# One reciprocal and one scaling of the exponentials per graph, in place of one per half graph, in a four-layer graph attention kernel

## Chip, cores and metric

The kernel runs on the 8 cores of one Trainium2 chip. Each core has 8 of the 64 graphs and no core talks to another. The metric is the device time of the slowest core, in microseconds (us); lower is better.

## What is computed

`x` holds 64 graphs of 128 nodes with 256 features, `adj` their 128x128 adjacencies. Four layers follow on each other:

```python
# layer 0: 8 heads of 32 features, then a layer norm
q, k, v = x @ Wq.T + bq, x @ Wk.T + bk, x @ Wv.T + bv
attn = softmax(q @ k.T / sqrt(32) + log(clip(adj, 1e-8)))      # per head, 128 x 128
x = layer_norm(x + (attn @ v) @ Wo.T + bo) * gamma + beta
# layers 1 and 3: one head, logits from two scalars of each node, masked by adj
f = x @ fc + b
x = x + softmax(leaky_relu(fq + fk.T + (1 - adj) * -1e9)) @ f
# layer 2: 8 heads like layer 0, logits + a_i + c_j + log(adj + 1e-9), no projection and no norm
x = x + attn @ v
```

## The kernel before

All of a core's data stay in its SBUF. The work is cut into items: an item is one pair of graphs in one attention layer, so items 0 to 3 are layer 0 and items 4 to 7 layer 2. The masked layers 1 and 3 of a pair follow their item two iterations later. Graph j (0 or 1) of item n is written (n,j) here. A graph's logits, for all 8 heads, are one tile `att[:, j]` of 128 x 8 x 128.

The engines' programs are written out by hand, one list for each engine, and they meet only through semaphores. Iteration t of the loop does item t's logits and softmax, the rest of item t-1's attention, the projections of item t+1, and pieces of masked items t-2 and t-3. An engine does its list in order: an instruction that waits holds all that stands behind it.

The softmax of one graph goes through four engines:

- VectorE (DVE) adds the edge bias to the scores in PSUM (`dve_add_edges`, L936) and takes each head's maximum (L945).
- ScalarE (ACT) takes the exponentials, one instruction for each head (L702), four heads to a half; each also leaves its row sums in `asum`.
- DVE takes the reciprocals of a half's sums (`dve_reciprocals`, L953).
- GpSimd (POOL) multiplies the half's exponentials, 128x512, by them in place (`pool_scale`, L1169).
- TensorE (PE) transposes the 8 heads (`pe_transpose_att`, L409) once both halves are scaled; ACT copies them out of PSUM (L710), and PE multiplies them with the values (L427).

In the last graph, (7,1), POOL scales heads 0 to 5 and DVE heads 6 and 7 (`dve_last_scale`, L959).

What stands around these steps, by line. On DVE, iterations 1 to 4 put the layer norm of item t-1 behind the second graph's last reciprocal: L987 (subtract the mean, times gamma, twice) and L994 (times the inverse deviation, plus beta, twice). Then the next iteration begins with L936. Between the second graph's two reciprocals DVE does the masked logits (L1036, L1041, L1044). L1009 splits the transposed X of the masked layer, L1059 adds the masked product to X; L867 and L1123 are a split of weights and an added constant, once each in item 0. On POOL, behind the second graph's scaling: `pool_add_row` (L1184), and in the next iteration `pool_masked_add_row` (L1191). Between the two graphs' scalings in iterations 1 to 4: the inverse deviation (L1196, L1199). On PE, transposes of (t,0) stand behind the key projection in iteration t, and those of (t,1) behind the first scores in iteration t+1; behind these come the masked product (L560), the transposes of X (L314) and the second scores (L393).

ACT's list in iteration t has the exponentials of (t,0), the queries' copy, the first half of (t,1), the copy L710 of (t,0), the second half of (t,1).

Of the kernel before, what the change touches and what calls it, by code (L numbers as in the profile page):

```python
# [17 lines left out]
ALU = mybir.AluOpType  # L18
# [4 lines left out]
G, N, D, H = 64 // CORES, 128, 256, 8  # L23
# [8 lines left out]
ITEMS = 2 * PAIRS  # L32
MASKED_AFTER = 2
LAST_POOL_HEADS = H - 2
HALF = H // 2
BOTH = (0, 1)
LAST = ITEMS - 1
# [26 lines left out]
def wait(eng, sem, value):  # L64

    if value > 0:
        eng.wait_ge(sem, value)
# [7 lines left out]
def layer_of(item):  # L75
    return item // PAIRS
# [6 lines left out]
def exists(item):  # L83
    return 0 <= item < ITEMS
# [12 lines left out]
def build(nc, x, adj, weights, fc_rev, smalls, row_consts, out):  # L97
    ctx = ExitStack()
    with ctx:  # L99
        def sb(name, shape, dt=FP32):  # L100
            return ctx.enter_context(nc.sbuf_tensor(name, shape, dt))

        def sem(name):
            return ctx.enter_context(nc.semaphore(name))
# [37 lines left out]
        asum = sb("asum", [P, 2, H])  # L142
        rsum = sb("rsum", [P, 2, H])
# [57 lines left out]
        v_ready, v_done = sem("v_ready"), sem("v_done")  # L201
        kb_ready, edge_done = sem("kb_ready"), sem("edge_done")
        s_ready, sum_done, max_done = sem("s_ready"), sem("sum_done"), sem("max_done")
        exp_half, rec_half, scale_half = sem("exp_half"), sem("rec_half"), sem("scale_half")
        at_ready, at_done, pv_ready = sem("at_ready"), sem("at_done"), sem("pv_ready")
        last_scale = sem("last_scale")
        ot_hi, ot_lo, ot_copied = sem("ot_hi"), sem("ot_lo"), sem("ot_copied")
# [188 lines left out]

        def pe_transpose_att(pe, n, j):
            g = 2 * n + j
            pe.wait_ge(scale_half, 2 * g + 2)
            if g == 2 * ITEMS - 1:  # L400
                pe.wait_ge(last_scale, 1)
            wait(pe, at_done, g)
            if j == 0:
                wait(pe, vx_done, 2 * (n + 1 - MASKED_AFTER))
            if n == 1 and j == 0:
                pe.wait_ge(gate_w_lo, 2)
                pe.wait_ge(gate_kq_done, 2)
            for s in range(H):
                mm = nc.tensor.transpose(AT[:, s, :], att[:, j, s, :], ident)  # L409
            mm.then_inc(at_ready, 1)  # L410
# [154 lines left out]
        def _(pe):  # L565
            pe_warm(pe, 6)
            for t in range(-1, LAST):
# [10 lines left out]
                if exists(t - 1):  # L578
                    pe_transpose_att(pe, t - 1, 1)
# [32 lines left out]
                if exists(t) and t != 0:  # L612
                    pe_transpose_att(pe, t, 0)
# [79 lines left out]
        def act_exps(act, n, j, hf):  # L693

            g = 2 * n + j
            if hf == 0:
                act.wait_ge(max_done, g + 1)
                wait(act, rec_half, 2 * (g - 1))
            elif g == 2 * ITEMS - 1:
                act.wait_ge(max_done, g + 2)  # L700
            for s in range(hf * HALF, (hf + 1) * HALF):
                ins = nc.scalar.activation(att[:, j, s, :], att[:, j, s, :], ACT.Exp, bias=negmax[:, j, s:s + 1],  # L702
                                           accum_out=asum[:, j, s:s + 1])
            ins.then_inc(exp_half, 1)
# [240 lines left out]
                nc.vector.tensor_reduce(negmax[:, j, heads], att[:, j, heads, :], AX.X, ALU.max, negate=True)\  # L945
                    .then_inc(max_done, 1)

        def dve_reciprocals(dve, n, j, hf):
            g = 2 * n + j
            dve.wait_ge(exp_half, 2 * g + hf + 1)  # L950
            wait(dve, scale_half, 2 * (g - 1))
            part = slice(hf * HALF, (hf + 1) * HALF)
            nc.vector.reciprocal(rsum[:, j, part], asum[:, j, part]).then_inc(rec_half, 1)  # L953

        def dve_last_scale(dve):

            dve.wait_ge(rec_half, 4 * ITEMS)
            heads = slice(LAST_POOL_HEADS, H)
            nc.vector.tensor_tensor(att[:, 1, heads, :], att[:, 1, heads, :],  # L959
                                    rsum[:, 1, heads].unsqueeze(2).broadcast_to([P, H - LAST_POOL_HEADS, N]),  # L960
                                    ALU.mult).then_inc(last_scale, 1)
# [101 lines left out]
        def _(dve):  # L1063
            nc.vector.memset(warm[:, :], 0.0).then_inc(warm_set, 1)
            dve_split_w(dve, 0)
            for t in range(-1, LAST):
                m = t - MASKED_AFTER
                if exists(t) and layer_of(t) == 1:
                    dve_edge_bias(dve, t)
                if exists(t):  # L1070
                    dve_add_edges(dve, t, 0)
                if exists(t - 1) and layer_of(t - 1) == 0:
                    dve_low_out(dve, t - 1, 0)
                if t == 0:
                    dve_low_x(dve, t + 1)
                if exists(m - 1):
                    dve_masked_reciprocal(dve, m - 1, BOTH)
                    dve_masked_out(dve, m - 1, BOTH)
                    dve_masked_low_x(dve, m, BOTH)
                if exists(t):  # L1080
                    dve_head_max(dve, t, 0)
                if t == 1:
                    dve_low_x(dve, t + 1)
                if m == 0:
                    dve_masked_low_x(dve, m, BOTH)
                if t not in (0, 1):
                    dve_low_x(dve, t + 1)
                if t == 0:
                    dve_gates(dve, 0)
                if exists(t):  # L1090
                    dve_add_edges(dve, t, 1)
                    dve_reciprocals(dve, t, 0, 0)
                if exists(t - 1) and layer_of(t - 1) == 0:
                    dve_low_out(dve, t - 1, 1)
                if t == 1:
                    dve_gates(dve, 1)
                    dve_gates_2(dve)
                if t == -1:
                    dve_low_w(dve, 1)
                    dve_low_w(dve, 2)  # L1100
                if exists(t):
                    dve_head_max(dve, t, 1)
                    dve_reciprocals(dve, t, 0, 1)
                if exists(t - 1):
                    if layer_of(t - 1) == 0:
                        dve_residual(dve, t - 1)
                    else:
                        dve_add_out(dve, t - 1, BOTH)
                dve_keys(dve, t + 1)
                if t == 0:  # L1110
                    dve_row0(dve)
                if exists(t):
                    dve_reciprocals(dve, t, 1, 0)
                if exists(m):
                    dve_masked_logits(dve, m, BOTH)
                if exists(t):
                    dve_reciprocals(dve, t, 1, 1)
                if exists(t - 1) and layer_of(t - 1) == 0:
                    dve_center(dve, t - 1)
                if t == 0:  # L1120
                    dve_low_w(dve, 3)
                    dve.wait_ge(log_done, 2)
                    nc.vector.tensor_scalar(log_adj[:, 1], log_adj[:, 1], row_all[:, R_G:R_ALL], None, ALU.add)\  # L1123
                        .then_inc(log_const, 1)
                if exists(t - 1) and layer_of(t - 1) == 0:
                    dve_norm(dve, t - 1)
# [4 lines left out]
            dve_masked_out(dve, LAST - 3, BOTH)  # L1131
            dve_masked_low_x(dve, LAST - 2, BOTH)
            dve_add_edges(dve, LAST, 1)
            dve_reciprocals(dve, LAST, 0, 0)
            dve_head_max(dve, LAST, 1)
            dve_reciprocals(dve, LAST, 0, 1)
            dve_masked_values(dve, LAST - 2)
            dve_add_out(dve, LAST - 1, BOTH)
            dve_reciprocals(dve, LAST, 1, 0)
            dve_reciprocals(dve, LAST, 1, 1)  # L1140
            dve_last_scale(dve)
            dve_masked_high_x(dve, LAST - 1)
            dve_masked_low_x(dve, LAST - 1, BOTH)
# [17 lines left out]

        def pool_scale(pool, n, j, hf):

            pool.wait_ge(rec_half, 2 * (2 * n + j) + hf + 1)
            last = n == LAST and j == 1 and hf == 1
            part = slice(hf * HALF, LAST_POOL_HEADS if last else (hf + 1) * HALF)
            nc.gpsimd.tensor_tensor(att[:, j, part, :], att[:, j, part, :],  # L1169
                                    rsum[:, j, part].unsqueeze(2).broadcast_to([P, part.stop - part.start, N]),  # L1170
                                    ALU.mult).then_inc(scale_half, 1)

        def pool_low_w(pool, first, last):
            for w in range(first, last):
# [27 lines left out]
        def _(pool):  # L1202
# [14 lines left out]
            for t in range(ITEMS):  # L1217
                m = t - MASKED_AFTER
                if t == 1:
                    pool.wait_ge(rest_hi, 1)  # L1220
                    pool_low_w(pool, *LATE_W[0])
                if exists(m):
                    pool_masked_add_row(pool, m, BOTH)
                pool_scale(pool, t, 0, 0)
                pool_scale(pool, t, 0, 1)
                if exists(t - 1) and layer_of(t - 1) == 0:
                    pool_inverse_std(pool, t - 1)
                pool_scale(pool, t, 1, 0)
                pool_scale(pool, t, 1, 1)
                pool_add_row(pool, t)  # L1230
                if t == 1:
                    pool.wait_ge(rest_hi, 2)
                    pool_low_w(pool, *LATE_W[1])
# [61 lines left out]
```

## Time and profile before

| | |
|---|---|
| median of 3 runs | 163.22 us (162.3 to 163.75) |
| the profiled execution: time | 163.57 us |
| its span on the slowest core (core 7) | 161.8 us; the other cores 157.0 to 160.9 |
| busy share of the span: PE / PE weight load / DVE / ACT / POOL | 84% / 70% / 75% / 69% / 43% |
| mean granted TensorE clock, core 7 | 0.935 of full speed; others 0.947 to 0.986 |
| busy in scalings (L1169) / reciprocals (L953) | 34.1 us / 5.6 us, 32 instructions each |

The span runs from the first to the last instruction of a core, and the time holds what lies around it. Times in rows are microseconds from the span's start. A busy share is an average over stages, so it does not say which engine the end waits for.

### The profile page before, as it was taken

The page shows a single profiled execution, that of the slowest core. Times are in us where ns is not written, and L with a number is a line of the kernel's source. Part 1 is how long each engine was busy: PE and PEld are TensorE (multiplying, and loading weights), DVE is VectorE, ACT ScalarE, POOL GpSimd, SP SyncE. Part 2 cuts the span into 40 slices and gives each one's busy share as a digit, 9 for nine tenths or more (in the row PEclk, how much of TensorE's full clock was granted, in tenths as well). Part 3 has the DMA queues.
Part 4 walks back from the last instruction along what each step waited for, and adds up shares of the span by engine and source line. Part 5 has one row for each costly group of instructions (what it writes and reads, how often), then busy time and mean ns, then how long its engine had stood idle before and what let it go on. Part 6 is the DMA issues. An engine that isn't in the chain of part 4 may idle for free. (4 is left out here: it accounts for less than half of the span.)

```text
span 161.8 us, 3428 instructions; the slowest of 8 cores (157.0 to 161.8 us)
## 1 busy us (share of the span) xinstructions
PE 136.6 (84%) x1132; PEld 112.6 (70%) x1132; DVE 121.7 (75%) x238; ACT 111.3 (69%) x400; POOL 69.7 (43%) x77
## 2 busy tenths in 40 slices
PE   6398899899838999779967999589988997957982
PEld 1196699589635997569945798369966996836760
DVE  0183564998596849997997879988866976969874
ACT  3139629999925768639881698619985997995770
POOL 1045022993694226615460254632553335468300
PEclk9969659999995699999996999999999999999999
DMA  4999920000000000000000000000000000100005
GB/s 74 279 256 297 297 118 0 0 2 6 0 0 0 4 0 0 0 4 2 0 2 0 4 2 0 0 4 2 0 4 0 0 4 0 67 2 4 0 0 194
DMA packets 2705, 6.59 MB, mean 41 GB/s; under 512 B 256, under 2 KB 1408, under 8 KB 2560
## 3 DMA queue, kind: packets, MB, share of 16 engines
q1 hardware_dynamic: 2544, 6.29, 13.2%
q8 instruction: 9, 0.15, 0.4%
q10 hardware_dynamic: 144, 0.08, 0.2%
q14 instruction: 8, 0.07, 0.1%
HBM read 5.32 MB, written 1.05 MB: 39 GB/s over the span
## 5 line engine op out<-in xcount | busy, mean ns | idle before, releaser
L1169 POOL TENSOR_TENSOR att<-att,rsum 128x512 f32<-128x512 f32 (+1 forms) x32 | 34.1, 1067 | 50.9 <-DVE rsum L953 50.9
L702 ACT ACTIVATE att<-att,negmax 128x128 f32<-128x128 f32 x128 | 49.8, 396 | 3.0 <-DVE negmax L945 3.0
L702 ACT ACTIVATION_READ_ACCUMULATOR att<-att,negmax 128x1 f32 x128 | 24.9, 194 | 0.0
L710 ACT COPY attT<-AT 128x1024 f32<-128x1024 f32 x16 | 16.2, 1012 | 8.8 <-PE AT L409 8.7
L393 PE MATMUL SC<-KBD,QT 64*128 64x256 f32 x128 | 20.5, 442 | 1.3 <-DVE att L936 1.3
L945 DVE TENSOR_REDUCE negmax<-att 128x8 f32<-128x1024 f32 (+1 forms) x17 | 19.5, 1150 | 0.0
L409 PE MATMUL AT<-small,att 128*128 128x128 f32 x128 | 16.8, 274 | 2.8 <-POOL att L1169 2.8
L409 PEld LDWEIGHTS AT<-small,att 128*128 128x128 f32 x128 | 14.2, 141 | 4.1 <-POOL att L1169 4.0
L1191 POOL TENSOR_TENSOR X<-X,row_all 128x512 f32<-128x512 f32 (+1 forms) x9 | 10.3, 1149 | 14.7 <-PE bank_a L314 12.4
L393 PEld LDWEIGHTS SC<-KBD,QT 64*128 64x128 f32 x128 | 12.6, 209 | 5.2 <-issue 4.2
L314 PE MATMUL bank_a<-small,X 128*128 128x128 f32 x56 | 9.8, 302 | 6.8 <-DMA small<-in_smalls 2.7
L314 PEld LDWEIGHTS bank_a<-small,X 128*128 128x128 f32 x56 | 6.9, 152 | 11.4 <-DMA small<-in_smalls 3.6
L936 DVE TENSOR_TENSOR att<-SC,log_adj 128x1024 f32<-128x1024 f32 x8 | 9.7, 1215 | 3.2 <-PE SC L393 3.2
L953 DVE RECIPROCAL rsum<-asum 128x4 f32<-128x4 f32 x32 | 5.6, 174 | 8.0 <-ACT att L702 7.7
L1184 POOL TENSOR_TENSOR X<-X,row_all 128x512 f32<-128x512 f32 x8 | 11.3, 1416 | 0.0
L910 DVE SCALAR_TENSOR_TENSOR KBD<-bank_a,small,head_mask 128x512 f32<-128x512 f32 x14 | 9.7, 737 | 1.4 <-PE bank_a L297 1.4
L427 PE MATMUL bank_d<-attT,V 128*32 128x128 f32 x240 | 10.1, 288 | 0.2 <-issue 0.2
L673 ACT CAST xT_hi<-bank_a 128x512 fp32r<-128x512 f32 x8 | 4.7, 586 | 8.0 <-PE bank_a L314 8.0
L560 PE MATMUL bank_cb<-VX,probT 128*128 128x256 f32 x24 | 7.1, 425 | 3.3 <-DVE edge_b L922 3.3
L936 DVE TENSOR_TENSOR att<-SC,edge_b 128x1024 f32<-128x1024 f32 x8 | 9.7, 1214 | 0.0
L728 ACT CAST mxT_hi<-bank_a 128x512 fp32r<-128x512 f32 x6 | 3.5, 587 | 8.8 <-PE bank_a L314 8.8
L279 PE MATMUL bank_cb<-w_hi,xT_hi 128*128 128x256 f32 (+1 forms) x32 | 9.5, 297 | 0.0
(182 smaller groups left out, 355.9 us busy)
## 6 DMA issues: line engine op xcount, KB each, us to landing
w_raw<-in_weights SPq DMA_DIRECT2D x1, 1280.0 KB, 17.1
w_raw<-in_weights SPq DMA_DIRECT2D x4, 256.0 KB, 6.7
row_all<-in_rows SPq DMA_DIRECT2D x1, 770.5 KB, 13.6
X<-in_x SPq DMA_DIRECT2D x1, 768.0 KB, 10.1
out<-X SPq DMA_DIRECT2D x3, 256.0 KB, 2.2
ADJ<-in_adj SPq DMA_DIRECT2D x1, 512.0 KB, 7.6
fc_raw<-in_fc_rev SPq DMA_DIRECT2D x1, 512.0 KB, 11.5
X<-in_x SPq DMA_DIRECT2D x1, 256.0 KB, 5.7
```

The source lines that it names most:

```text
L314: mm = nc.tensor.transpose(o[:, k * PN + j * N:k * PN + (j + 1) * N], X[:, 2 * pair + j, k * P:(k + 1) * P], ident)
L393: mm = nc.tensor.matmul(SC[:, at:at + HPR, :], QT[feats, m, part], KBD[feats, m, :, part], start=True, stop=True)
L409: mm = nc.tensor.transpose(AT[:, s, :], att[:, j, s, :], ident)
L427: mm = nc.tensor.matmul(attend_bank(n, j)[r * DK:(r + 1) * DK, j * D + m * N:j * D + (m + 1) * N], V[:, n % 2, j, h * DK:(h + 1) * DK], at ...
L702: ins = nc.scalar.activation(att[:, j, s, :], att[:, j, s, :], ACT.Exp, bias=negmax[:, j, s:s + 1], accum_out=asum[:, j, s:s + 1])
L710: nc.scalar.copy(attT[:, j, :, :], AT[:, :, :]).then_inc(at_done, 1)
L910: ins = nc.vector.scalar_tensor_tensor(KBD[:, m, :, :], key_bank(n)[:, m * PN:(m + 1) * PN].unsqueeze(1).broadcast_to([P, HPR, PN]), bcol[ ...
L936: nc.vector.tensor_tensor(att[:, j, :, :], SC[:, :, :], edges.unsqueeze(1).broadcast_to([P, H, N]), ALU.add).then_inc(sum_done, 1)
L945: nc.vector.tensor_reduce(negmax[:, j, heads], att[:, j, heads, :], AX.X, ALU.max, negate=True)\
L1169: nc.gpsimd.tensor_tensor(att[:, j, part, :], att[:, j, part, :], rsum[:, j, part].unsqueeze(2).broadcast_to([P, part.stop - part.start, N ...
L1184: nc.gpsimd.tensor_tensor(xp, xp, row.unsqueeze(1).broadcast_to([P, 2, D]), ALU.add).then_inc(xb_done, 1)
L1191: nc.gpsimd.tensor_tensor(xp, xp, row.unsqueeze(1).broadcast_to([P, len(js), D]), ALU.add)\
```

## The change

Each graph has one reciprocal over all 8 heads' sums and one scaling of all 8 heads (128x1024), in place of two of each. `dve_reciprocals` waits for both halves of the exponentials. It stands where the second half's reciprocal stood, and `pool_scale` where the second half's scaling stood or would follow the first. The exponentials stay in halves. In the last graph POOL scales its 6 heads in one instruction. Semaphores count graphs, not halves.

```diff
         def pe_transpose_att(pe, n, j):
             g = 2 * n + j
-            pe.wait_ge(scale_half, 2 * g + 2)
+            pe.wait_ge(scale_done, g + 1)
...
             if hf == 0:
                 act.wait_ge(max_done, g + 1)
-                wait(act, rec_half, 2 * (g - 1))
+                wait(act, rec_done, g - 1)
...
-        def dve_reciprocals(dve, n, j, hf):
+        def dve_reciprocals(dve, n, j):
             g = 2 * n + j
-            dve.wait_ge(exp_half, 2 * g + hf + 1)
-            wait(dve, scale_half, 2 * (g - 1))
-            part = slice(hf * HALF, (hf + 1) * HALF)
-            nc.vector.reciprocal(rsum[:, j, part], asum[:, j, part]).then_inc(rec_half, 1)
+            dve.wait_ge(exp_half, 2 * g + 2)
+            wait(dve, scale_done, g - 1)
+            nc.vector.reciprocal(rsum[:, j, :], asum[:, j, :]).then_inc(rec_done, 1)
 
         def dve_last_scale(dve):
 
-            dve.wait_ge(rec_half, 4 * ITEMS)
+            dve.wait_ge(rec_done, 2 * ITEMS)
...
                 if exists(t):
                     dve_add_edges(dve, t, 1)
-                    dve_reciprocals(dve, t, 0, 0)
...
                     dve_head_max(dve, t, 1)
-                    dve_reciprocals(dve, t, 0, 1)
+                    dve_reciprocals(dve, t, 0)
...
-                if exists(t):
-                    dve_reciprocals(dve, t, 1, 0)
                 if exists(m):
                     dve_masked_logits(dve, m, BOTH)
                 if exists(t):
-                    dve_reciprocals(dve, t, 1, 1)
+                    dve_reciprocals(dve, t, 1)
...
-        def pool_scale(pool, n, j, hf):
-
-            pool.wait_ge(rec_half, 2 * (2 * n + j) + hf + 1)
-            last = n == LAST and j == 1 and hf == 1
-            part = slice(hf * HALF, LAST_POOL_HEADS if last else (hf + 1) * HALF)
+        def pool_scale(pool, n, j):
+
+            pool.wait_ge(rec_done, 2 * n + j + 1)
+            last = n == LAST and j == 1
+            part = slice(0, LAST_POOL_HEADS if last else H)
             nc.gpsimd.tensor_tensor(att[:, j, part, :], att[:, j, part, :],
                                     rsum[:, j, part].unsqueeze(2).broadcast_to([P, part.stop - part.start, N]),
-                                    ALU.mult).then_inc(scale_half, 1)
+                                    ALU.mult).then_inc(scale_done, 1)
...
-                pool_scale(pool, t, 0, 0)
-                pool_scale(pool, t, 0, 1)
+                pool_scale(pool, t, 0)
                 if exists(t - 1) and layer_of(t - 1) == 0:
                     pool_inverse_std(pool, t - 1)
-                pool_scale(pool, t, 1, 0)
-                pool_scale(pool, t, 1, 1)
+                pool_scale(pool, t, 1)
                 pool_add_row(pool, t)
```

## Rows read from the trace of the kernel before

**Rows 1.** Timeline, DVE and POOL, item 2 to 3: start, us, engine, line, operation

```profile
62.02 1.04 POOL L1169 TENSOR_TENSOR att<-att,rsum 128x512 f32<-128x512 f32 x1 [0.39 <-DVE rsum L953]
62.55 0.79 DVE L1041 SCALAR_TENSOR_TENSOR leaky<-logit 128x256 f32<-128x256 f32 x1
63.90 0.18 DVE L953 RECIPROCAL rsum<-asum 128x4 f32<-128x4 f32 x1
64.00 0.45 DVE L987 SCALAR_TENSOR_TENSOR yres<-yres,mv,row_all 128x256 f32<-128x256 f32 x1
64.16 1.19 POOL L1169 TENSOR_TENSOR att<-att,rsum 128x512 f32<-128x512 f32 x1 [1.10 <-DVE rsum L953]
64.37 1.26 DVE L987 SCALAR_TENSOR_TENSOR yres<-yres,mv,row_all 128x256 f32<-128x256 f32 x1
65.31 1.45 POOL L1184 TENSOR_TENSOR X<-X,row_all 128x512 f32<-128x512 f32 x1
65.67 1.38 DVE L994 SCALAR_TENSOR_TENSOR X<-yres,rstd,row_all 128x256 f32<-128x256 f32 x1
...
67.36 1.21 DVE L936 TENSOR_TENSOR att<-SC,log_adj 128x1024 f32<-128x1024 f32 x1
```

**Rows 2.** Timeline of ACT, the end of the exponentials of (2,1)

```profile
63.68 0.19 ACT L702 ACTIVATION_READ_ACCUMULATOR att<-att,negmax 128x1 f32 x1
```

**Rows 3.** Groups of POOL by form: count, then busy us and mean ns

```profile
L1196 POOL TENSOR_TENSOR veps<-mv,ln_eps 128x2 f32<-128x2 f32 x4 | 0.8, 195 | 7.3 <-DVE mv L982 7.3
```

**Rows 4.** Timeline, POOL and PE: scaling and transposes of (3,0)

```profile
75.58 1.04 POOL L1169 TENSOR_TENSOR att<-att,rsum 128x512 f32<-128x512 f32 x1 [0.59 <-DVE rsum L953]
...
77.85 1.04 PE L409 MATMUL AT<-small,att 128*128 128x128 f32 x8
```

**Rows 5.** Timeline, POOL, PE and DVE in item 1: (1,0), then the reciprocal of (1,1)

```profile
38.41 1.04 POOL L1169 TENSOR_TENSOR att<-att,rsum 128x512 f32<-128x512 f32 x1 [1.59 <-DVE rsum L953]
39.87 1.03 PE L409 MATMUL AT<-small,att 128*128 128x128 f32 x8
43.53 0.18 DVE L953 RECIPROCAL rsum<-asum 128x4 f32<-128x4 f32 x1 [1.75 <-ACT att L702]
```

**Rows 6.** Timeline, POOL, PE, ACT and DVE in items 5 to 7

```profile
113.36 1.04 POOL L1169 TENSOR_TENSOR att<-att,rsum 128x512 f32<-128x512 f32 x1 [0.59 <-DVE rsum L953]
114.66 1.04 PE L409 MATMUL AT<-small,att 128*128 128x128 f32 x8
115.85 1.01 ACT L710 COPY attT<-AT 128x1024 f32<-128x1024 f32 x1
118.70 1.04 POOL L1169 TENSOR_TENSOR att<-att,rsum 128x512 f32<-128x512 f32 x1 [1.41 <-DVE rsum L953]
120.04 1.04 PE L409 MATMUL AT<-small,att 128*128 128x128 f32 x8
121.98 0.48 DVE L1059 SCALAR_TENSOR_TENSOR X<-bank_cb,prec,X 128x256 f32<-128x256 f32 x1 [0.71 <-PE bank_cb L560]
...
134.22 1.04 POOL L1169 TENSOR_TENSOR att<-att,rsum 128x512 f32<-128x512 f32 x1 [1.41 <-DVE rsum L953]
135.83 1.04 PE L409 MATMUL AT<-small,att 128*128 128x128 f32 x8
```

**Rows 7.** Timeline, DVE, POOL and PE: the last graph, (7,1)

```profile
145.51 0.42 DVE L959 TENSOR_TENSOR att<-att,rsum 128x256 f32<-128x256 f32 x1
145.56 0.85 POOL L1169 TENSOR_TENSOR att<-att,rsum 128x256 f32<-128x256 f32 x1 [0.50 <-DVE rsum L953]
146.46 1.09 PE L409 MATMUL AT<-small,att 128*128 128x128 f32 x8 [1.36 <-POOL att L1169]
```

**Rows 8.** Windows from L936 to L936: items 2, 3, 4; the clock is the third from last

```profile
47.91:67.36 19.45, 18.04 (x140) 14.92 (x140) 14.90 (x28) 13.13 (x48) 8.98 (x9) 0.82 0.00 1
67.36:85.50 18.14, 14.80 (x139) 12.60 (x138) 16.48 (x34) 13.11 (x50) 7.88 (x8) 1.00 0.01 2
85.50:104.98 19.48, 17.25 (x142) 14.37 (x142) 16.57 (x33) 12.93 (x49) 7.88 (x8) 0.91 0.01 1
```

More of the change, by code:

```diff
@@ L203, in build @@
         s_ready, sum_done, max_done = sem("s_ready"), sem("sum_done"), sem("max_done")
-        exp_half, rec_half, scale_half = sem("exp_half"), sem("rec_half"), sem("scale_half")
+        exp_half, rec_done, scale_done = sem("exp_half"), sem("rec_done"), sem("scale_done")
         at_ready, at_done, pv_ready = sem("at_ready"), sem("at_done"), sem("pv_ready")
@@ L1133, in _ @@
             dve_add_edges(dve, LAST, 1)
-            dve_reciprocals(dve, LAST, 0, 0)
             dve_head_max(dve, LAST, 1)
-            dve_reciprocals(dve, LAST, 0, 1)
+            dve_reciprocals(dve, LAST, 0)
             dve_masked_values(dve, LAST - 2)
             dve_add_out(dve, LAST - 1, BOTH)
-            dve_reciprocals(dve, LAST, 1, 0)
-            dve_reciprocals(dve, LAST, 1, 1)
+            dve_reciprocals(dve, LAST, 1)
             dve_last_scale(dve)
```

## The prediction, made before the change was run

> **What bounds the kernel now.** I read the table of engines first: no engine is busy for the whole span, so the end is set by a loop that passes from engine to engine, and the question is which engine hands over last at each pass. I then read VectorE's (DVE's) and GpSimd's (POOL's) rows side by side where item 2 gives way to item 3 [rows 1]. DVE takes the reciprocal of the second half of graph (2,1) at 63.90, goes straight on to the layer norm of item 1 (L987, L994), and starts item 3's first logits (L936) at 67.36; none of these rows has idle time ahead of it. That stretch of DVE is on the path. What it hangs on is ScalarE: the last accumulator read of the exponentials of (2,1) ends at 63.87 [rows 2], 0.03 us before the reciprocal starts.
>
> The second thing to see in [rows 1] is that POOL and DVE shut each other out. L987 runs twice on the same shape: 0.45 us where POOL has not begun, 1.26 us where POOL's scaling is under way. That scaling ends at 64.16 + 1.19 = 65.35 and the slow L987 at 64.37 + 1.26 = 65.63, 0.28 later. The same with POOL's next instruction: L1184 ends at 66.76, the first L994 at 67.05, 0.29 later. And L1041 ends at 63.34, 0.28 after the scaling that runs from 62.02 to 63.06. So a DVE operation that reads two SBUF tensors is held until POOL's instruction is over; the ones that read PSUM or one tensor are not (L936 keeps its 1.21). The Trainium skill says this too ("SBUF — State Buffer", the section on the two sides of SBUF: the pair of ports that DVE and GpSimd share is an exclusive lock, held for the full instruction). By that rule a longer POOL instruction delays DVE by all that it is longer; if the two split a bandwidth instead, DVE's delay here would be about half, and the sum some 1.7 us smaller; the three distances of 0.28 to 0.29 agree with the lock.
>
> **The change, part by part.**
>
> *Reciprocals: 32 of 0.18 us become 16.* The reciprocals of first halves lie either before a maximum that nothing waits for yet or before a wait of DVE for ScalarE, so the 16 saved slots of about 0.1 us count as nothing; in the layer-norm items (t = 1 to 4) the cover is the exponentials [rows 2]. The remaining ones have 8 columns for 4; a few hundredths at most, left out.
>
> *The price of one longer scaling.* A scaling of 128x512 takes 1.04 us [rows 1]; 128x1024 is not in the trace. A POOL tensor-tensor of two columns takes 0.195 us [rows 3], and if that is the fixed part, 512 columns more cost 1.04 - 0.19 = 0.85 us. Upper bound: no fixed part, 1.04. Lower bound: the 128x256 scaling lasts 0.85 [rows 7], naively 0.19 less than 512 columns, so 0.38 for 512 more. But that row stands behind L959, which holds DVE until 145.93 [rows 7]; from there it runs 0.48, which is near the upper bound. I take 0.85 (call it d). The work that was done beside the second half's exponentials now comes after the last of them, so every graph's scaling ends d later than now, unless it waits for something else.
>
> The Trainium skill ("GPSIMD Engine Reference", section 3.1) puts two-input element-wise work at about 2.6 cycles of 1.2 GHz per element; 512 more columns would then be an estimated 1.11 us and the sum 9.3 us. Here 512 columns with all overhead take 1.04 [rows 1], so this case's row is below the page's figure, and I use the row.
>
> *First graphs, (t,0).* In item 3 the scaling starts at 75.58, ends at 76.62, and PE transposes at 77.85 [rows 4]: 1.2 us of slack, more than d. Items 2 and 4 have that much or more. Cost nothing. In item 1 the scaling ends at 39.45 and PE starts at 39.87 [rows 5]: with 0.05 us of handover the slack is about 0.35, the transposes slip 0.5, their ScalarE copy and the exponentials of (1,1) with them, and DVE is already waiting for those (1.75 us idle before the reciprocal at 43.53 [rows 5]). +0.5. In item 5 the scaling ends at 114.40, PE starts at 114.66, its eight transposes end at 115.70 and ScalarE copies at 115.85 [rows 6]: slack 0.20 + 0.13, so 0.85 - 0.33 = +0.52 on the copy, and on the second exponentials of (5,1), which are queued behind it. Item 6 repeats item 5: +0.52.
>
> In item 0, the second scaling now queues behind the first, so part of d is already there, and DVE's next logits wait behind a weight split and a 1.5 us constant add: nothing, with 0.2 either way.
>
> *Second graphs, (t,1), t = 1 to 4.* The reciprocal stays where ScalarE puts it. POOL's scaling then holds the shared port d longer; the second L987 is held d longer; L1184, queued behind the scaling on POOL, starts d later and holds the first L994 d longer; L936 of the next item follows it on DVE without a gap [rows 1]. So 4 x 0.85 = 3.40. PE's transposes of (t,1) slip by the same d and meet the same wait. What POOL has queued behind (L1184, L1191, the inverse deviation) is asked for a period later, so costs nothing more.
>
> *Second graphs of items 5 and 6.* No layer norm here, so no lock; the price runs through PE. Scaling (5,1) ends at 119.74, PE transposes at 120.04 [rows 6], slack 0.25. Shift 0.52 + 0.85 - 0.25 = 1.12. Behind the transposes PE does the masked product L560, for which DVE (L1059) waits 0.71 already [rows 6]; DVE's L1009, PE's X transposes and the exponentials of item 6 follow. So 1.12 for the period. Item 6: its scaling ends at 135.26 and PE starts at 135.83 [rows 6], slack 0.52: 0.52 + 0.85 - 0.52 = 0.85.
>
> *Last graph.* POOL scales 6 heads in one instruction (768 columns) where now the last one has 256; 512 more after the reciprocal. PE waits for it already, 1.36 us [rows 7]. L959 still takes the port first. +0.85.
>
> **Sum:** 0.5 + 3.40 + 1.12 + 0.85 + 0.85 = 6.7 us. The profiled execution has a span of 161.8 and a time of 163.57, so 170.3 by its own account; it lies 0.35 above the median of 163.22, so I forecast 170.0. With d = 0.38 the same terms are 0.05, 1.52, 0.18, 0.05 and 0.38: 2.2 us; with d = 1.04, 0.7 + 4.16 + 1.5 + 1.2 + 1.04 = 8.6.
>
> **The rivals.**
>
> *B. The longer waits let PE's clock fall in more periods.* Items 3 and 4 do the same work; item 3's period ran at a granted clock of 1.00 in 18.14 us, item 4's at 0.91 in 19.48 [rows 8]; its PE spent a part of it at the lower of the two levels (1.2 GHz, not 2.4). Item 2's, at 0.82, took 19.45. A dip costs about 1.3 us. The change makes PE's idle stretches at the handovers longer. One or two dips more in the slowest core: 171.3 to 172.6. Against it: the slowest core has these two already.
>
> *C. POOL's cost is mostly fixed,* d = 0.38: 165.4. For it speaks the bare length of the 128x256 row, against it that this row is blocked [rows 7].
>
> *D. The lock is not on the path in items 1 to 4:* something on PE or ACT is as late as L994, so DVE's four terms vanish: 170.0 - 3.4 = 166.6. Against it: L936 starts right behind L994.
>
> *E. Faster.* POOL no longer scales the first half of (t,1) while DVE does the masked logits, so L1041 isn't held (it would end at 62.55 + 0.45 = 63.00 for 63.34) and two reciprocals go: 0.43 us off DVE in items 2 to 4, 1.3 in all, 161.9. It decides only if ScalarE is done with its exponentials by 0.4 us earlier than DVE gets to the reciprocal, and if the whole-graph scaling costs nothing more. [rows 2] show them at the same moment, so DVE will only wait.
>
> That the change doesn't do what it says is not open: the halves are gone from every call.
>
> **How the numbers follow.** Forecast 0.63 (its own range 168.5 to 171.5), B 0.18, C 0.08, D 0.09, E 0.02. The range runs from C to the upper end of B: 165.4 to 172.6. 1% (1.6 us) is about what this measurement can tell from no change: slower by more, 0.94 (C lies just beyond and may fall short: same 0.04); faster 0.02.
>
> **What the next profile would show.** 16 scalings, 15 of them 128x1024 near 1.9 us, up to 2.1 where L987 makes them wait; L1041 short; the second L987 of items 1 to 4 near 2.1 us and ending 0.28 after POOL; the starts of L936 on DVE 0.85 further apart per period in items 2 to 4; PE waiting for POOL ahead of the transposes of most second graphs. I would be wrong if the long scaling took under 1.5 us, if L987 ran beside it, or if ScalarE turned out to be the later one at the layer norm.

## The result, and the profile after

The change made the kernel slower: 171.59 us median of 4 runs (171.29 to 172.47), from 163.37 for the kernel before beside it. The ratio is 1.053, with a 95% interval of 1.046 to 1.061. The forecast was 170.0, in a range of 165.4 to 172.6: 6.7 us of loss, where 8.2 were measured.

The profiled execution took 171.52 us, its slowest core (now core 1) 169.7. First the page of the changed kernel: busy us, mean ns of one, idle time ahead and what ended it.

```profile
L1163 POOL TENSOR_TENSOR att<-att,rsum 128x1024 f32<-128x1024 f32 (+1 forms) x16 | 31.0, 1938 | 62.5 <-DVE rsum L952 62.5
L409 PE MATMUL AT<-small,att 128*128 128x128 f32 x128 | 18.2, 287 | 9.2 <-POOL att L1163 9.1
L952 DVE RECIPROCAL rsum<-asum 128x8 f32<-128x8 f32 x16 | 3.2, 202 | 10.5 <-ACT att L702 10.3
```

POOL's scalings, 32 of 34.1 us before, are 16 of 31.0 now: the merge saves 3 us of POOL's time. The reciprocals fall from 5.6 to 3.2 us. And PE now stands idle for 9.2 us ahead of the attention transposes because POOL isn't done. Less work, and a later end.

The stretch that answers to [rows 1], item 2 to 3, timeline of DVE and POOL in the changed kernel. (The changed text is shorter, so L987, L994, L1041 and L1184 are L986, L993, L1040 and L1178 here.)

```profile
60.72 0.43 DVE L1040 SCALAR_TENSOR_TENSOR leaky<-logit 128x256 f32<-128x256 f32 x1
61.25 0.42 DVE L1043 TENSOR_REDUCE nmax<-leaky 128x2 f32<-128x256 f32 x1
62.15 0.20 DVE L952 RECIPROCAL rsum<-asum 128x8 f32<-128x8 f32 x1 [0.48 <-ACT att L702]
62.27 2.47 DVE L986 SCALAR_TENSOR_TENSOR yres<-yres,mv,row_all 128x256 f32<-128x256 f32 x2
62.43 2.03 POOL L1163 TENSOR_TENSOR att<-att,rsum 128x1024 f32<-128x1024 f32 x1 [2.57 <-DVE rsum L952]
64.42 1.45 POOL L1178 TENSOR_TENSOR X<-X,row_all 128x512 f32<-128x512 f32 x1
64.77 1.78 DVE L993 SCALAR_TENSOR_TENSOR X<-yres,rstd,row_all 128x256 f32<-128x256 f32 x2
66.47 1.21 DVE L936 TENSOR_TENSOR att<-SC,log_adj 128x1024 f32<-128x1024 f32 x1
```

From the reciprocal to the next L936 it is 66.47 - 62.15 = 4.32 us, as against 67.36 - 63.90 = 3.46 before: 0.86 more. The scaling ends at 64.46 and L986 at 64.74, 0.28 later, the same distance as before. L1040, free of POOL, takes 0.43 for 0.79, and DVE then waits the 0.48 us that it gained: ScalarE is the later one, so what rival E needed, a ScalarE that is done early, was not there.

The clock differs from core to core, so the end of one core says little about a part of the kernel. I therefore cut each core's timeline at the starts of L936 (a period runs from an item's first L936 to the next item's) and took for each period the least of the eight cores. In every period but item 2's the least comes from a stretch at full granted clock, or is matched there within 0.01 us. In item 2 all eight cores had a spell at the lower clock, before and after; the least ones ran at 0.90 and 0.91, so they can be compared, and the rows above show the same 0.86.

| period | before | after | difference | forecast |
|---|---|---|---|---|
| item 0 | 12.40 | 13.27 | +0.87 | 0 |
| item 1 | 16.76 | 17.90 | +1.14 | +1.35 |
| item 2 | 17.82 | 18.68 | +0.86 | +0.85 |
| item 3 | 18.13 | 18.98 | +0.85 | +0.85 |
| item 4 | 18.28 | 19.15 | +0.87 | +0.85 |
| item 5 | 15.00 | 15.61 | +0.61 | +0.52 |
| item 6 | 15.52 | 16.82 | +1.30 | +1.12 |
| item 7, to its second L936 | 4.04 | 4.45 | +0.41 | +0.33 |
| the rest | 22.21 | 23.09 | +0.88 | +0.85 |
| sum | | | +7.79 | +6.72 |

The forecast's terms are divided at the same places here (1.12 for the transposes of (5,1) falls 0.52 in period 5 and 0.60 in period 6, and so on). What is left to 8.2, some 0.4 us, lies in the start, in which transfers are awaited, and in the clock.

The clock shows best at the end. Windows of 3 us in the changed kernel around the last graph's scaling, core 1 and then core 6: length, busy time of PE, PE weight load, DVE, ACT and POOL; the granted clock is the third column from last.

```profile
147.00:150.00 3.00, 1.18 (x9) 0.94 (x10) 1.50 (x4) 3.00 (x16) 1.90 (x1) 1.00 0.00 0
150.00:153.00 3.00, 1.87 (x12) 1.47 (x10) 2.40 (x6) 1.10 (x2) 2.60 (x2) 0.57 0.00 0
153.00:156.00 3.00, 3.00 (x26) 2.26 (x25) 0.97 (x3) 1.39 (x2) 1.78 (x2) 0.50 0.00 0
```

```profile
146.00:149.00 3.00, 1.08 (x8) 0.84 (x9) 1.50 (x4) 3.00 (x17) 1.90 (x1) 1.00 0.00 0
149.00:152.00 3.00, 1.64 (x16) 1.40 (x14) 2.53 (x6) 1.18 (x3) 2.52 (x2) 1.00 0.00 0
152.00:155.00 3.00, 2.99 (x46) 2.05 (x44) 1.24 (x3) 2.36 (x6) 1.84 (x2) 1.00 0.00 0
```

Core 1 fell to 0.50, half speed (1.2 GHz), soon after 150, after a window with 1.18 us of matmuls in 3; core 6, with 1.08 in the like window, stayed at full speed. The rest took 25.40 us on core 1 and 23.09 on core 6. Before the change the eight cores lay between 22.21 and 22.77.

### The profile page after: what moved, and what is told of

Read it like the earlier page. It is cut to its first block and busy times, and to the rows that moved or that the text cites. A ratio compares the mean times of both kernels' runs of the same rounds, so it can differ in the third digit from the quotient of the medians.

```text
span 169.7 us, 3382 instructions; the slowest of 8 cores (166.5 to 169.7 us)
## 1 busy us (share of the span) xinstructions
PE 137.8 (81%) x1132; PEld 111.1 (65%) x1132; DVE 121.7 (72%) x222; ACT 111.8 (66%) x400; POOL 66.8 (39%) x61
## 5 line engine op out<-in xcount | busy, mean ns | idle before, releaser
L1163 POOL TENSOR_TENSOR att<-att,rsum 128x1024 f32<-128x1024 f32 (+1 forms) x16 | 31.0, 1938 | 62.5 <-DVE rsum L952 62.5
L409 PE MATMUL AT<-small,att 128*128 128x128 f32 x128 | 18.2, 287 | 9.2 <-POOL att L1163 9.1
L393 PE MATMUL SC<-KBD,QT 64*128 64x256 f32 x128 | 19.4, 422 | 1.0 <-DVE att L936 0.8
L945 DVE TENSOR_REDUCE negmax<-att 128x8 f32<-128x1024 f32 (+1 forms) x17 | 19.5, 1150 | 0.2
L314 PE MATMUL bank_a<-small,X 128*128 128x128 f32 x56 | 10.7, 322 | 7.8 <-DMA small<-in_smalls 3.5
L314 PEld LDWEIGHTS bank_a<-small,X 128*128 128x128 f32 x56 | 7.7, 166 | 12.6 <-DMA small<-in_smalls 4.5
L393 PEld LDWEIGHTS SC<-KBD,QT 64*128 64x128 f32 x128 | 12.0, 200 | 5.0 <-issue 4.1
L936 DVE TENSOR_TENSOR att<-SC,log_adj 128x1024 f32<-128x1024 f32 x8 | 9.7, 1215 | 2.5 <-PE SC L393 2.5
L1178 POOL TENSOR_TENSOR X<-X,row_all 128x512 f32<-128x512 f32 x8 | 11.3, 1415 | 0.0
L560 PE MATMUL bank_cb<-VX,probT 128*128 128x256 f32 x24 | 8.2, 476 | 3.4 <-DVE edge_b L922 3.4
L952 DVE RECIPROCAL rsum<-asum 128x8 f32<-128x8 f32 x16 | 3.2, 202 | 10.5 <-ACT att L702 10.3
L986 DVE SCALAR_TENSOR_TENSOR yres<-yres,mv,row_all 128x256 f32<-128x256 f32 x8 | 9.9, 1277 | 0.0
L936 DVE TENSOR_TENSOR att<-SC,edge_b 128x1024 f32<-128x1024 f32 x8 | 9.7, 1213 | 0.0
```

Of the source, the lines that this page charges most:

```text
L314: mm = nc.tensor.transpose(o[:, k * PN + j * N:k * PN + (j + 1) * N], X[:, 2 * pair + j, k * P:(k + 1) * P], ident)
L393: mm = nc.tensor.matmul(SC[:, at:at + HPR, :], QT[feats, m, part], KBD[feats, m, :, part], start=True, stop=True)
L936: nc.vector.tensor_tensor(att[:, j, :, :], SC[:, :, :], edges.unsqueeze(1).broadcast_to([P, H, N]), ALU.add).then_inc(sum_done, 1)
L986: nc.vector.scalar_tensor_tensor(yres[:, j, :], yres[:, j, :], mv[:, j, 0:1], rows[:, R_GAMMA, :], ALU.subtract, ALU.mult).then_inc(z_done, 1)
L1178: nc.gpsimd.tensor_tensor(xp, xp, row.unsqueeze(1).broadcast_to([P, 2, D]), ALU.add).then_inc(xb_done, 1)
```

## The experiments

Each is the kernel before with two functions that say for which graphs there is one reciprocal or one scaling, and in five of them one or more moved instructions. The core of the edit, the same in all (POOL's part alike, with `one_scaling`):

```diff
+            whole = one_reciprocal(n, j)
+            if whole and hf == 0:
+                return
...
-            part = slice(hf * HALF, (hf + 1) * HALF)
-            nc.vector.reciprocal(rsum[:, j, part], asum[:, j, part]).then_inc(rec_half, 1)
+            part = slice(0 if whole else hf * HALF, (hf + 1) * HALF)
+            nc.vector.reciprocal(rsum[:, j, part], asum[:, j, part]).then_inc(rec_half, 2 if whole else 1)
```

With True for both it does the change's work in the change's order, but it is a little slower than the change. A merged reciprocal starts 0.09 us after the last exponential here and 0.03 in the change, and a merged scaling 0.14 us after the end of the reciprocal and 0.08 in the change (medians of the rows in which the engine stood waiting; in the rows below, 64.72 + 0.20 to 65.07, and above, 62.15 + 0.20 to 62.43). Halves keep 0.03 and 0.08. So a graph merged in this form carries about 0.12 us that the change doesn't have. Which step of the semaphores takes it was not tested.

"By periods" below means the sum of the least periods, as in the table, above the kernel before.

**One reciprocal, two scalings**

```diff
+def one_reciprocal(n, j):
+    return True
+def one_scaling(n, j):
+    return False
```

> One reciprocal per graph as in the change, but POOL scales in two instructions of 128x512. My theory: what costs is that POOL's work for a graph begins only after its last exponential, so two instructions of 1.04 us behind one reciprocal cost what one of 1.90 us costs: 171.6 us, within 1 us. In items 2 to 4 DVE's two-input operations then take turns with POOL (scaling, L987, scaling, L994, row add, L994), and the next L936 starts some 4.25 us after the reciprocal, as against 4.32 in the changed kernel and 3.46 before. Rival: the long instruction itself is the cost, because it holds the port in one piece; then two pieces give most of the loss back, 164 to 166 us.

171.69 us against 163.41 (1.050, 1.042 to 1.057); by periods +8.2. So from item 1 on the length of the instruction is not the cost: cut in two, and as late, it costs no less (within 0.12 us in items 1 to 4; 0.2 to 0.4 more per period later, where the second instruction's fixed part and the handover come on top). Item 0 is the exception, 0.34 in place of 0.87 (more on it below). The order of turns came as expected. DVE, then POOL, item 2 to 3 of this kernel (here L998 is the mean's subtraction and L1005 the scaling by the deviation):

```profile
63.17 0.20 DVE L964 RECIPROCAL rsum<-asum 128x8 f32<-128x8 f32 x1 [0.53 <-ACT att L710]
63.29 1.61 DVE L998 SCALAR_TENSOR_TENSOR yres<-yres,mv,row_all 128x256 f32<-128x256 f32 x2
64.94 2.56 DVE L1005 SCALAR_TENSOR_TENSOR X<-yres,rstd,row_all 128x256 f32<-128x256 f32 x2
67.42 1.21 DVE L944 TENSOR_TENSOR att<-SC,log_adj 128x1024 f32<-128x1024 f32 x1
...
63.46 2.35 POOL L1183 TENSOR_TENSOR att<-att,rsum 128x512 f32<-128x512 f32 x2 [2.62 <-DVE rsum L964]
65.77 1.45 POOL L1198 TENSOR_TENSOR X<-X,row_all 128x512 f32<-128x512 f32 x1
```

L998 gets its turn after the first half and L1005 pays instead; 67.42 - 63.17 = 4.25 from the reciprocal to L936.

**Two reciprocals, one scaling**

```diff
+def one_reciprocal(n, j):
+    return False
+def one_scaling(n, j):
+    return True
```

> One scaling of 128x1024 per graph as in the change, but two reciprocals of four heads as before. My theory: the reciprocals of first halves lay under other work, so 16 of them more cost nothing: 171.6 us, within 0.5 us. Rival: the change did save DVE some 0.1 us on each, 1.6 in all, beneath its larger loss; then this kernel takes about 173.2 us.

172.86 us against 163.41 (1.058, 1.053 to 1.064); by periods +8.1, as against 7.8 for the change. The 0.3 us is not the price of the 16 reciprocals of first halves. In items 5 and 6, at full clock, the rows stay level until the scaling, and each scaling that PE waits for starts 0.04 us later: the handover above costs 0.06 more, and the reciprocal of four heads is 0.02 shorter. That gives 0.04, 0.09 and 0.04 in items 5, 6 and 7. So the first halves' reciprocals show no price. The median lies further up, near the rival's figure, but the intervals of the two kernels overlap and the periods don't show it: this kernel's slowest core had a mean clock of 0.93.

**First graphs alone, second graphs alone**

```diff
+def one_reciprocal(n, j):      # and one_scaling the same
+    return j == 0              # j == 1 in the other kernel
```

> Only the first graph (t,0) of each item has one reciprocal and one scaling; the second keeps its halves. My theory: slack covers it in items 2 to 4; items 1, 5 and 6 pay about 0.3, 0.6 and 0.5 us through PE's transposes and ScalarE's copy, the last item little: 164.9 to 165.3 us, from 163.4. L936 to L936 stays at 18.13 us in item 3. Rival: every graph pays its 0.86 us, then half of the 8.2 us: 167.5.

> Only the second graph (t,1) of each item has one reciprocal and one scaling. My theory: 0.86 us in each of items 1 to 4 by the port, about 0.9 in item 0 (the constant add on log_adj is held behind the long scaling), 0.6 and 0.35 in items 5 and 6, 0.86 in the last: 6.1 us, 169.5. Rival: both graphs pay alike, 167.5.

First graphs alone: 165.99 (1.021, 1.013 to 1.029); by periods +2.6, in items 1, 5, 6 (0.77, 0.74, 0.74) and the rest (0.37), and 0.00 to -0.04 in items 2 to 4. The slack of [rows 4] does cover d there. Second graphs alone: 171.57 (1.051, 1.044 to 1.059), by periods +7.0. The rival of equal shares is out, but both kernels took longer than I expected (165 and 169.5). The two add up to 9.6 us, not to the change's 7.8. A part of that is the longer handover: the kernels below that merge every graph in this form also have 0.73 to 0.74 and 1.54 to 1.55 in items 5 and 6, just what the two have together there (0.74 and 0.00; 0.74 and 0.81). Item 1 does not add up: 0.77 and 0.90 alone, and 1.19 with both and the row add early. That a slip of (t,0) moves the waits that (t,1) meets would explain it; this was not tested by itself.

**The row add ahead of the scaling**

```diff
                 pool_scale(pool, t, 0, 1)
+                if 0 < t < LAST:
+                    pool_add_row(pool, t)
...
                 pool_scale(pool, t, 1, 1)
-                pool_add_row(pool, t)
+                if not (0 < t < LAST):
+                    pool_add_row(pool, t)
```

This is the test of the lock (POOL's instruction holding DVE's until it ends): the row add has nothing to do with the softmax, only its place behind the scaling matters. It was put into the changed kernel and into the kernel before.

> The changed kernel, with POOL's row add (L1178 there) of items 1 to 6 ahead of the second graph's scaling, where POOL waits anyway. My theory of the lock: in items 2 to 4 the first L993 is then held by nothing, so L936 of the next item comes some 0.9 us earlier: 2.7 us less than the changed kernel, 168.9, the three periods back at 18.1 to 18.3; item 1 stays, since the weight split L1169 takes the row add's place behind the scaling. Rival: the reciprocal is late because of ScalarE and TensorE, and DVE's long operations only fill the wait; then 171.6 as before.

> The kernel before, halves kept, with POOL's row add of items 1 to 6 ahead of the second graph's scalings. My theory of the lock: the same 0.9 us in each of items 2 to 4 that the changed kernel paid more: 160.6 us, periods near 17.2. Rival (the lock is not on the path): 163.4.

In the changed kernel: 169.39 us (1.036, 1.031 to 1.042); items 2, 3 and 4 at 17.85, 18.15 and 18.30, 0.83 to 0.85 less than in the change. The whole gains 2.2 us and not 2.7; items 5 to the end stand 0.6 higher here, by the handovers. With halves: 159.99 us (0.980, 0.975 to 0.984); the same three at 16.84, 17.23 and 17.39, 0.89 to 0.98 less than before, no other period changed by more than 0.1. DVE from the reciprocal on, in the changed kernel with the early row add (POOL's scaling last), and with halves:

```profile
64.72 0.20 DVE L964 RECIPROCAL rsum<-asum 128x8 f32<-128x8 f32 x1 [0.53 <-ACT att L710]
64.84 2.47 DVE L998 SCALAR_TENSOR_TENSOR yres<-yres,mv,row_all 128x256 f32<-128x256 f32 x2
67.35 0.88 DVE L1005 SCALAR_TENSOR_TENSOR X<-yres,rstd,row_all 128x256 f32<-128x256 f32 x2
68.15 1.22 DVE L944 TENSOR_TENSOR att<-SC,log_adj 128x1024 f32<-128x1024 f32 x1
...
65.07 1.96 POOL L1183 TENSOR_TENSOR att<-att,rsum 128x1024 f32<-128x1024 f32 x1 [2.68 <-DVE rsum L964]
```

```profile
63.53 0.18 DVE L964 RECIPROCAL rsum<-asum 128x4 f32<-128x4 f32 x1
63.63 1.64 DVE L998 SCALAR_TENSOR_TENSOR yres<-yres,mv,row_all 128x256 f32<-128x256 f32 x2
65.30 0.88 DVE L1005 SCALAR_TENSOR_TENSOR X<-yres,rstd,row_all 128x256 f32<-128x256 f32 x2
66.09 1.22 DVE L944 TENSOR_TENSOR att<-SC,log_adj 128x1024 f32<-128x1024 f32 x1
```

L1005 takes 0.88 for the pair where it took 1.78 (1.77 with halves) behind the row add. What remains between the two kernels, 2.47 and 1.64 for L998, is the scaling's own hold: 0.83 us, nearly all of the 0.86 that the change costs per item. A rival in which ScalarE or PE were as late as L994 (D) is out.

**The constant add out of item 0**

```diff
                     dve_low_w(dve, 3)
-                    dve.wait_ge(log_done, 2)
-                    nc.vector.tensor_scalar(log_adj[:, 1], ... ALU.add).then_inc(log_const, 1)
...
                 if m == 0:
                     dve_masked_low_x(dve, m, BOTH)
+                    dve.wait_ge(log_done, 2)
+                    nc.vector.tensor_scalar(log_adj[:, 1], ... ALU.add).then_inc(log_const, 1)
```

> The changed kernel, with the constant add on log_adj (L1119 there) moved on DVE from item 0 to an idle place in item 2. My theory: item 0's 0.87 us came from this operation, held behind the scaling of (0,1) though it reads only one tensor; without it the period of item 0 falls by more than that 0.87, to 11.9 us or less, and the other periods stay: 169 to 170.3 us. Rival: item 0 is longer because PE's transposes of (0,0) and (0,1) come later; then its period stays near 13.3.

173.95 us (1.061, 1.051 to 1.072), no gain, where I expected 169 to 170.3. The period of item 0 did fall, to 11.77, by 1.50, but item 1 grew from 17.90 to 19.09 and took 1.19 back: the X copy of ScalarE (behind its weight cast and its copy of the transposes) is nearly as late there, and DVE waits 1.23 us for it. By periods the kernel stands at +8.1, beside +7.8 for the change, but 0.6 of it, in items 5 to the end, are the handovers; its median is higher still, with slowest cores at clocks of 0.92. That the constant add is held is shown by its own rows, first in the changed kernel (DVE and POOL, item 0), then in this one in its free place, then in the kernel with one reciprocal and two scalings, again in item 0:

```profile
27.55 2.39 DVE L1119 TENSOR_SCALAR log_adj<-log_adj,row_all 128x1024 f32<-128x1024 f32 x1
29.86 1.21 DVE L936 TENSOR_TENSOR att<-SC,log_adj 128x1024 f32<-128x1024 f32 x1
...
27.15 2.23 POOL L1163 TENSOR_TENSOR att<-att,rsum 128x1024 f32<-128x1024 f32 x1 [1.20 <-DVE rsum L952]
```

```profile
51.64 0.74 DVE L1098 TENSOR_SCALAR log_adj<-log_adj,row_all 128x1024 f32<-128x1024 f32 x1
```

```profile
28.24 1.53 DVE L1134 TENSOR_SCALAR log_adj<-log_adj,row_all 128x1024 f32<-128x1024 f32 x1
```

0.74 us free, 2.39 behind the scaling, which ends at 29.38, and 1.53 where the scaling is in two. The last row also speaks against the rival. In that kernel PE's transposes of (0,0) and (0,1) start 0.48 and 0.92 us later after L936 than in the change, and yet the period of item 0 is 12.75 us against 13.27. So the hold sets the end of item 0. What it is worth to the whole kernel is less: without it items 0 and 1 together were only 0.3 us shorter, as the wait for ScalarE comes next.

**Item 0 alone, and items 5 to 7 alone**

```diff
+def one_reciprocal(n, j):      # and one_scaling the same
+    return n == 0              # n >= 5 in the other kernel
```

> Only item 0 has one reciprocal and one scaling per graph. My theory after the last runs: its period is 0.9 us longer (the constant add L1123 is held behind the long scaling of (0,1)), and item 1's is not shorter for it: 164.2 us. Rival, as the prediction had it: the slip is covered by the end of item 1, so the two periods together are 0 to 0.2 us longer: 163.4.

> Only items 5, 6 and 7 have one reciprocal and one scaling per graph. My theory: their price is their own and needs no port (no layer norm is left there): 0.6 and 1.3 us in the periods of items 5 and 6, 0.4 and 0.9 in item 7, nothing in the periods before; 3.2 us in all, 166.5. Rival: what the late periods of the changed kernel show was handed down from the earlier ones; then at most d = 0.86 for the last graph, 164.2.

Item 0 alone: 163.52 us (1.001, 0.994 to 1.008), so no difference that this measurement shows. By periods item 0 has 0.92 more and item 1 0.03 less, as my theory said; item 2, in which every core had a spell at the lower clock, has 0.37 more, and no other changes by more than 0.01. Theory and rival differ by less than the interval's width, so the 0.9 us stands on the profile only.

Items 5 to 7 alone: 167.81 us against 163.95 (1.024, 1.013 to 1.035); periods 0 to 4 within 0.06 of before, items 5, 6 and 7 at +0.73, +1.55 and +0.54 and the rest at +0.94, 3.8 in all. So the late price is its own and was not handed down from the earlier items. It is 0.6 more than within the change, where the three periods and the rest hold 3.2, but not because the late items stand alone: the two kernels of this form that merge every graph and move an instruction have the same 0.73 to 0.74, 1.54 to 1.55, 0.53 and 0.95 to 0.98. The 0.6 is the longer handover of this form, 0.12 for each slip that counts.

**A faster version**

If POOL's instructions hold DVE's, those that can stand elsewhere should. Beside the early row add, with halves kept: the constant add as above, and the weight split that follows item 1's scalings.

```diff
                     pool_masked_add_row(pool, m, BOTH)
+                if t == 3:
+                    pool.wait_ge(rest_hi, 2)
+                    pool_low_w(pool, *LATE_W[1])
...
-                if t == 1:
-                    pool.wait_ge(rest_hi, 2)
-                    pool_low_w(pool, *LATE_W[1])
```

> As the last one, and the weight split L1175 of item 1 moved on POOL to an idle place in item 3, and the constant add L1123 moved on DVE to item 2. By the lock, item 1 gains some 1.75 us (L994 twice at 0.47 in place of 2.70) and item 0 up to 1.3: 157.6 to 158.5 us. Rival: other waits on PE and ScalarE take over and less than half of that is seen: 160.

156.34 us against 163.3 (0.955, 0.949 to 0.961). By periods -4.9: items 0 and 1 give 1.45 and 0.69 (the rival's other waits took 1.1 of item 1's 1.75), items 2 to 4 give 0.89 to 1.01. The median fell by 2.1 us more than that, to less than I expected: the eight cores' clocks are 0.978 to 1.000 here, where the kernel before had 0.935 to 0.986.

In the last run the first graphs of items 2 to 4 are merged on top of this (`j == 0 and 2 <= n <= 4` for both functions).

> The kernel with POOL's row add, weight split and DVE's constant add moved, halves kept, but the first graphs of items 2, 3 and 4 merged as in the change. My theory: those three have about 1.2 us of slack ahead of PE's transposes, so it is the same within 0.2 us in each of the three periods: 156.3 us in all, 154.9 to 157. Rival: each of them pays 0.86, 2.6 us in all: 158.9.

155.68 us (0.953, 0.945 to 0.960), the three periods at 16.81, 17.24 and 17.39, those of the version without it at 16.81, 17.23 and 17.39. Merging where there is slack is free, and gains nothing.

## Why the prediction was right, and where it was off

The forecast was 1.6 us short, and item 0 is the largest part of that.

- **Where the price comes from** held: the scaling of a graph can only begin after its last exponential, and cut in two at that late place it costs no less in every item but item 0 (the kernel with one reciprocal and two scalings).
- **d = 0.85**: measured 1.90 against 1.04, so 0.86. The fixed part of 0.195 from [rows 3] was the right reading; the blocked 128x256 row of [rows 7], which runs 0.48 after its release, pointed to the upper bound of 1.04, and its bare length gave 0.38. The last graph's 768 columns took 1.71 us, again behind DVE's L958.
- **Items 2 to 4, the lock**: 0.86, 0.85 and 0.87 for 0.85. That DVE's L986 ends 0.28 us behind POOL's longer scaling is shown by the rows after, and the row-add kernels move the end of these periods by it. What the Trainium skill calls an exclusive lock ("SBUF — State Buffer", the section on the two sides of SBUF) agrees with this.
- **Items 1, 5, 6, 7**: 1.14, 0.61, 1.30, 1.29 (with the rest) for 1.35, 0.52, 1.12, 1.18. The slacks were read a little too wide or too narrow, by up to 0.2 us each. The signs held, the order did not: item 1 was forecast as the dearest and came third.
- **Item 0 is the step that missed**: "nothing, with 0.2 either way" against 0.87. Its working had DVE's constant add as cover. It is not cover but one of the held: L1123 reads one SBUF tensor, and the prediction said that such operations are not held. That the add took 1.5 us, in the prediction's own words, was already a sign of the hold: free, it takes 0.74. The other half of the step, that the second scaling queues behind the first, was read on core 7, whose item 0 took 16.19 us at a lowered clock. On core 2, whose item 0 took 12.41, POOL stands idle for 0.31 us between the two until the reciprocal comes, so no part of d was there already.
- **The reciprocals, "count as nothing"**: held. The kernel with two reciprocals shows no gain or loss from them.
- **Rival B**, more spells at the lower clock: partly there. In the profiled executions one core of eight had such a spell in item 4 before and six after, in item 5 three and five. At the end of the changed kernel they take up to 2.3 us on one core. But the least periods explain 7.8 of 8.2 without more of them. How often such a spell falls on the slowest core was not tested by itself.

## What to carry to other kernels

Merging two half instructions saves their fixed part once, here 0.18 us of POOL for each pair, and pays for it the overlap that the first half had: if the second half's input is the last to come, the merged instruction ends a whole half later. Ask of each merge which input comes last and who waits for the output, and leave the halves where that is the path. And look for what a shared resource holds: an instruction whose own result was not what the path waited for (the row add) cost 0.9 us in each of three periods by its place alone.

## What was not expected of the hardware

A DVE operation with a single SBUF input was held by POOL as well: the constant add took 0.74 us free, 1.52 behind a 128x512 scaling and 2.39 behind a 128x1024 one. DVE's maxima (L945), also with one SBUF input, kept their 1.2 us beside the scalings in the kernel before. The Trainium skill ("SBUF — State Buffer", the section on the two sides of SBUF) lists, beside two SBUF inputs, operations in a two-port mode as held; these rows agree with it if the add from SBUF to SBUF ran in such a mode, which no row here names.
